# An adaptive layer-norm block on one core: the first stage in a new order of work

## What was changed

Stage one in another order.

All of stage one is laid out anew: what comes before the repeated part (`lead`), the repeated part (`slot`), and what comes after it are written out for each engine, each in an order of its own. Stage one's PSUM tiles get other banks. Values and attention of a sample stand four slots behind its convolution's slot instead of one and two, and TensorE runs its slots only from t = 1 to 11; the rest stands in the lists before and after. The weights come in four pieces instead of three, the modulation's first two of six parts ahead of the others, and the tokens in six pieces instead of five, with one more before the taps. There are four banks for query products instead of two, and 11 of the 16 products stand behind the last sample's attention, around the slots' product, turning and norm. Eleven warm-up products remain at the start, with one later in the opening, and four before the experts. The waits are named anew with their helpers; the arithmetic stays.

```diff
@@ -46,13 +46,13 @@
 
 
 SETUP_PARTS, SETUP_W = columns([
-    ("ident", P), ("c_t", NS), ("slot_t", S), ("vec", 17), ("pad", 3), ("wmod", 6 * D),
-    ("w_in", 2 * I), ("conv_w", G * CG), ("d_wq", D), ("mask_j", H), ("mask_r", HPC),
+    ("ident", P), ("c_t", NS), ("slot_t", S), ("vec", 17), ("pad", 3), ("wmod_a", 2 * D),
+    ("w_in", 2 * I), ("wmod_b", 4 * D), ("d_wq", D), ("mask_j", H), ("mask_r", HPC), ("conv_w", G * CG),
     ("fc_t", IC * D), ("out_t", IC * D), ("cproj", IC * D), ("d_wk_t", D), ("d_wv", D), ("d_wo", D), ("c_wq", D),
     ("c_wo", D)])
 
-SETUP_LOADS = (0, SETUP_PARTS["w_in"][0], SETUP_PARTS["fc_t"][0], SETUP_W)
-X_LOADS = (0, 1, 4, 6, 10, NS)
+SETUP_LOADS = (0, *(SETUP_PARTS[n][0] for n in ("w_in", "wmod_b", "fc_t")), SETUP_W)
+X_LOADS = (0, 1, 2, 4, 6, 10, NS)
 XRES_LOADS = (0, 4, 8, NS)
 LATE_PARTS, LATE_W = columns([
     ("c_wk", D), ("c_wv", D), ("e_g_t", S), ("e_b_t", S), ("e_b2_t", S)])
...
-        hn_ps = bank(0, T)
-        av_ps = bank(0, HPC, S)
-        s_ps = bank(1, HC, T)
+        hn_ps = bank(7, T)
+        p_ps = bank(1, IC, T)
+        gate_ps = bank(3, IC, T)
+        conv_ps = bank(4, IC, T)
         hT_ps = bank(2, TT, I)
-        out_ps = bank(2, T)
-        conv_ps = bank(3, IC, T)
-        y_ps = bank(3, TT, D)
-        p_ps = bank(4, IC, T)
-        pT_ps = bank(4, TT, HS)
-        yT_ps = bank(4, T)
-        gate_ps = bank(5, IC, T)
-        x1_ps = bank(6, TT, D)
-        n2_ps = bank(6, T)
-        v_ps = bank(7, TT, D)
+        y_ps = bank(4, TT, D)
+        yT_ps = bank(5, T)
+        out_ps = bank(6, T)
+        x1_ps = bank(1, TT, D)
+        n2_ps = bank(5, T)
+        s_ps = bank(2, HC, T)
+        v_ps = bank(5, TT, D)
+        pT_ps = bank(0, TT, HS)
+        av_ps = bank(7, HPC, S)
+
+        moda_ps = bank(6, 2, NS)
+        modb_ps = bank(6, 4, NS)
+        slot_ps = bank(2, S)
+        fc_ps = bank(1, D)
+        key_ps = bank(6, HS)
+        outm_ps = bank(4, D)
+        bias_ps = bank(5, 6)
+
+        q_ps_of = [bank(n, T) for n in (6, 3, 1, 4)]
+        o_ps = bank(7, NS, S)
+        oT_ps = bank(7, 2, P)
+        eT_ps = bank(0, T)
 
...
         @block.sync
@@ -334,11 +341,13 @@
             load_x(1)
             load_setup(2)
             load_x(2)
+            load_setup(3)
+            load_x(3)
             load_xres(0)
             for b in range(NS):
                 spread_taps(b)
                 if b < 2:
-                    load_x(3 + b)
+                    load_x(4 + b)
                 if 2 <= b < 4:
...
-            pe.wait_ge(means_ok, 1)
-            keep_warm(11, 2, means[:, :])
-            pe.wait_ge(c_ready, 1)
-            pe.wait_ge(setup_in[0], 16)
-            for m in range(6):
-                ins = mm(ps[:, 1, m * NS:(m + 1) * NS], wmod[:, m, :], c_silu[:, :])
-            ins.then_inc(mod_mm, 1)
-            keep_warm(2, 2)
-
...
+            def attend(b):
+                wait(pe, ev["hn_ok"], b + 8)
+                wait(pe, ev["attm_ok"], b)
+                wait(pe, ev["v_ok"], b + 1)
+                for i in range(TT):
+                    for c in range(HC):
+                        j = slice(c * JC, (c + 1) * JC)
+                        ins = mm(av_ps[j], val[:, i, j], prob_t[:, i, c * P:(c + 1) * P], i == 0, i == TT - 1)
+                ins.then_inc(ev["av_mm"], 1)
 
...
             def slot(t):
-                if t == -2:
-                    gate(0)
+                if exists(t - 2):
+                    norm2_to_features(t - 2)
+                if exists(t - 1):
+                    project_mlp(t - 1)
+                if exists(t):
+                    inner_to_tokens(t)
+                    inner_product(t)
                 if exists(t + 3):
                     norm_to_features(t + 3)
-                if t == -3:
-                    pe.wait_ge(setup_in[1], 16)
-                    mm(bank(7, S), part("d_wq"), part("slot_t")).then_inc(slot_q_mm, 1)
-                    keep_warm(7, 2)
+                if exists(t - 1):
+                    residual_to_tokens(t - 1)
+                if exists(t - 2):
+                    scores(t - 2)
+                if exists(t - 4):
+                    values(t - 4)
+                if exists(t):
+                    project_out(t)
+                if exists(t + 2):
+                    gate(t + 2)
+                if exists(t):
+                    inner_to_features(t)
+                if exists(t - 3):
+                    prob_to_tokens(t - 3)
                 if exists(t + 1):
                     conv(t + 1)
-                if exists(t):
-                    project_mlp(t)
-                if exists(t + 2) and t > -2:
-                    gate(t + 2)
-                if t == NS - 1:
-                    query(0, 1)
-                if exists(t):
-                    residual_to_tokens(t)
-                if exists(t - 2):
-                    if t == LAST:
-                        query(7, 8, 9, 10)
-                    prob_to_tokens(t - 2)
-                if exists(t + 1):
-                    inner_to_tokens(t + 1)
-                if exists(t - 1):
-                    values(t - 1)
+                if exists(t - 4):
+                    attend(t - 4)
                 if exists(t + 3):
                     in_product(t + 3)
-                if t == -2:
-                    keep_warm(6, 2)
-                    more_setup()
-                    keep_warm(6, 2)
-                if exists(t + 1):
-                    inner_product(t + 1)
-                if t == NS - 1:
-                    query(2)
-                if exists(t - 2):
-                    attend(t - 2)
-                if t == NS - 1:
-                    query(3, 4)
-                if exists(t):
-                    norm2_to_features(t)
-                if t == NS - 1:
-                    query(5, 6)
-                if exists(t + 1):
-                    project_out(t + 1)
-                    inner_to_features(t + 1)
-                if exists(t):
-                    scores(t)
-
-            for t in range(FIRST, LAST + 1):
+
+            def lead():
+                modulation_first()
+                norm_to_features(0)
+                keep_warm(1, 0)
+                in_product(0)
+                slot_product()
+                norm_to_features(1)
+                gate(0)
+                modulation_rest()
+                in_product(1)
+                out_product()
+                norm_to_features(2)
+                gate(1)
+                key_product()
+                fc_means()
+                norm_to_features(3)
+                conv(0)
+                bias_products()
+                inner_to_tokens(0)
+                in_product(2)
+                gate(2)
+                inner_product(0)
+                project_out(0)
+                inner_to_features(0)
+                conv(1)
+                in_product(3)
+
+            pe.wait_ge(means_ok, 1)
+            keep_warm(11, 0, means[:, :])
+            lead()
+            for t in range(1, 12):
                 slot(t)
-
-
+            project_mlp(11)
+            norm2_to_features(10)
+            inner_to_tokens(12)
+            inner_product(12)
+            residual_to_tokens(11)
+            values(8)
+            gate(14)
+            scores(10)
+            norm_to_features(15)
+            conv(13)
+            attend(8)
+            inner_to_features(12)
+            prob_to_tokens(9)
+            project_out(12)
+            norm2_to_features(11)
+            in_product(15)
+            project_mlp(12)
+            inner_to_tokens(13)
+            inner_product(13)
+            values(9)
+            scores(11)
+            residual_to_tokens(12)
+            project_out(13)
+            inner_to_features(13)
+            conv(14)
+            attend(9)
+            prob_to_tokens(10)
+            gate(15)
+            project_mlp(13)
+            inner_to_tokens(14)
+            norm2_to_features(12)
+            inner_product(14)
+            residual_to_tokens(13)
+            values(10)
+            scores(12)
+            project_out(14)
+            inner_to_features(14)
+            prob_to_tokens(11)
+            conv(15)
+            attend(10)
+            project_mlp(14)
+            inner_to_tokens(15)
+            norm2_to_features(13)
+            inner_product(15)
+            values(11)
+            residual_to_tokens(14)
+            scores(13)
+            prob_to_tokens(12)
+            inner_to_features(15)
+            query(3)
+            project_out(15)
+            norm2_to_features(14)
+            project_mlp(15)
+            attend(11)
+            residual_to_tokens(15)
+            scores(14)
+            prob_to_tokens(13)
+            values(12)
+            query(1)
+            query(0)
+            norm2_to_features(15)
+            attend(12)
+            scores(15)
+            values(13)
+            prob_to_tokens(14)
+            attend(13)
+            values(14)
```

(224 more changed lines are left out.)

793 lines of the change are left out of this document (490 added, 303 removed).

## What the kernel has to compute

```python
mod = (_silu(L0_c) @ L0_wmod).reshape(16, 6, 1, -1)      # sa, ca, ga, sb, cb, gb
h = _layernorm(x) * (1 + ca) + sa
p = h @ in_proj_w.T; h, gate = p[..., :I], silu(p[..., I:])        # I = 256
h = (causal_grouped_conv(h, conv_w) + conv_b) * gate
m = silu(_layernorm(h) @ fc_w.T + fc_b) @ cproj_w.T + cproj_b
x = x + ga * ((m + h) @ out_w.T)
h = _layernorm(x) * (1 + cb) + sb
o = slots + mha(slots, h, h)                             # 16 slots, 16 heads
o = o + expert(_layernorm(o))                            # 16 experts, 128 -> 512 -> 128
x = x + gb * mha(h, o, o)                                # queries: h @ c_Wq
```

## The kernel as it stood

| | before |
|---|---|
| median of 3 runs | 256.63 us (256.48 to 256.67) |
| the profiled execution, its own time | 257.5 us |
| its span in the trace | 255.4 us |
| TensorE (PE) busy | 239.6 us, 94% |
| its weight loads (PEld) | 190.8 us, 75% |
| VectorE (DVE) busy | 188.4 us, 74% |
| ScalarE (ACT) busy | 138.3 us, 54% |
| GpSimd (POOL) busy | 102.2 us, 40% |
| granted TensorE clock, mean | 0.997 |
| share of PE in the chain of work that ended last | 79% |

### One profiled run, no edit

One profiled execution on the slowest core, in us unless ns is written; L12 is line 12 of the kernel. 1 busy time (PEld: TensorE's weight loads), 2 busy tenths in 40 slices (PEclk: granted clock), 3 DMA queues, 4 the chain that ended last, 5 costly groups with the idle time before them and its releaser, 6 DMA issues.

```text
span 255.4 us, 5355 instructions
## 1 busy us (share of the span) xinstructions
PE 239.6 (94%) x1808; PEld 190.8 (75%) x1808; DVE 188.4 (74%) x634; ACT 138.3 (54%) x344; POOL 102.2 (40%) x204
## 2 busy tenths in 40 slices
PE   7889999999999999999999989778999989999983
PEld 7887667877877887787788757555556878888862
DVE  2557678988888898898789788532564299999980
ACT  2222446655754755575485445575354437777862
POOL 2112345434522533452344034100100149999982
PEclk9999999999999999999999999999999999999998
DMA  7794775586468539647751899000000001111111
GB/s 209 259 359 180 247 263 228 202 302 240 190 234 300 192 133 325 214 163 291 274 192 57 274 231 360 4 0 0 0 4 4 0 0 36 49 42 64 44 42 61
DMA packets 16155, 40.02 MB, mean 157 GB/s; under 512 B 1792, under 2 KB 4096, under 8 KB 14592
## 3 DMA queue, kind: packets, MB, share of 16 engines
q1 hardware_dynamic: 16128, 39.69, 44.9%
HBM read 20.71 MB, written 2.10 MB: 89 GB/s over the span
## 4 chain that ended last, share of the span: by engine, by line
PE 79%; DVE 6%; ACT 5%; issue 3%; DMA 3%; POOL 2%; SPq 0%; POOLq 0%; DVEq 0%; ACTq 0%
PE ps L604 63%; PE ps L607 15%; DMA x_in<-x_tok 3%; POOL rs L377 1%; ACT h_all L468 1%; DVE st L1004 1%; DVE ug L1171 1%; DVE work L1203 1%; ACT L493 1%; DVE work L1031 0%; ACT sw L548 0%; ACT prob_t L479 0%; DVE prob L1213 0%; ACT prob_t L576 0%; ACT val L519 0%
## 5 line engine op out<-in xcount | busy, mean ns | idle before, releaser
L604 PE MATMUL ps<-work,sw 128*128 128x256 f32 x192 | 50.4, 386 | 0.8 <-ACT work L456 0.7
L607 PE MATMUL ps<-sw,work 128*128 128x128 f32 x258 | 45.6, 280 | 1.8 <-DVE work L1220 0.8
L375 POOL TENSOR_TENSOR ve<-mv,eps 128x2 f32<-128x2 f32 x32 | 6.3, 197 | 95.0 <-DVE mv L1010 85.5
L607 PEld LDWEIGHTS ps<-sw,work 128*128 128x128 f32 x258 | 30.6, 141 | 14.3 <-DVE work L1055 4.4
L604 PEld LDWEIGHTS ps<-work,sw 128*128 128x128 f32 x192 | 33.8, 190 | 5.0 <-ACT work L456 1.2
L456 ACT ACTIVATE work<-ps,mod 128x256 f32<-128x256 f32 x16 | 9.0, 565 | 44.1 <-PE ps L604 40.9
L377 POOL TENSOR_TENSOR rs<-ve,half_neg 128x2 f32<-128x2 f32 x32 | 22.3, 697 | 2.5
L604 PE MATMUL ps<-w,sw 128*32 128x256 f32 (+1 forms) x384 | 21.4, 348 | 0.2
L414 POOL TENSOR_TENSOR work<-k_t,sw 128x256 f32<-128x256 f32 x16 | 9.8, 617 | 23.3 <-DVE k_t L1187 22.7
L604 PE MATMUL ps<-sw 128*128 128x128 f32 (+1 forms) x134 | 18.3, 276 | 0.0
L604 PEld LDWEIGHTS ps<-sw 128*128 128x128 f32 x134 | 17.0, 192 | 1.8 <-issue 1.4
(11 more groups left out here) (136 smaller groups left out, 536.2 us busy)
## 6 DMA issues: line engine op xcount, KB each, us to landing
w<-p SPq DMA_DIRECT2D x64, 257.5 KB, 2.5
w<-e_w SPq DMA_DIRECT2D x6, 1024.0 KB, 5.1
wg<-e_wg SPq DMA_DIRECT2D x4, 1024.0 KB, 5.2
out<-xres SPq DMA_DIRECT2D x16, 128.0 KB, 1.7
w<-e_w SPq DMA_DIRECT2D x1, 1280.0 KB, 8.9
xres<-x_feat SPq DMA_DIRECT2D x2, 512.0 KB, 6.5
xres<-x_feat SPq DMA_DIRECT2D x1, 1024.0 KB, 6.3
x_in<-e_b SPq DMA_DIRECT2D x4, 256.0 KB, 5.0
```

The lines of the kernel that those rows point to most:

```text
L375: nc.gpsimd.tensor_tensor(ve[:, :], mv[:, :, 1], eps[:, :], ALU.add).then_inc(ve_ok, 1)
L604: return nc.tensor.matmul(dst, lhs, rhs, start=first, stop=last)
L607: return nc.tensor.transpose(dst, src, ident)
```

## Expected

The prediction took TensorE to bound the repeated part, with gains mainly at the two ends. It summed 256.6 - 0.5 (repeated part) - 2 (opening) - 4.5 (end) = 249.6 us, between 245.5 and 253.5 us.

## Measured

The edit saved 5.0% of the run time.

The changed kernel takes 243.35 us (median of 4 runs, 242.57 to 245.16), the kernel before 256.56 us beside it (4 runs, 256.29 to 256.67): a ratio of 0.9495, with a 95% interval of 0.9455 to 0.9535. That is 13.2 us less, nearly twice what was forecast. Some executions of a kernel fall into a slower state: ratios here are of the fast ones alone, medians and ranges of all.

A forecast was written before the change was run, and what follows sets the result against it.

The forecast's parts named there:

- the two ends: Opening and end of stage one, where TensorE idles or runs useless products: said to hold what can be won.
- the term for the repeated part: Repeated part, TensorE busy 36.00 of 36.00 us: only small stalls between unlike products to win, -0.5 us, give or take 2.
- The opening: Before the first convolution: smaller first weights piece and later bias products start the pipeline about 2 us earlier, capped by bytes.
- The end: Last convolution to first expert products: attention, values and 11 queries fill most of 4.1 us idle and replace little filler, -4.5 us.
- The strongest way to the other side: Repeated part: new order adds a wait, 0.5 us in each of 16 samples, 8 us, about 258 us; chance of slower 0.10.
- The smaller rival: At the start: fewer warm-up products could lower the granted clock, then 1.00; no size or chance of its own given.

## Afterwards

### Why the prediction was wrong

The direction was right, and so were TensorE as the bound and the two ends as places of gain; the sum of three terms, 7 us, was too small by nearly half, and 243.35 us lies below the range of 245.5 to 253.5 us. The step that failed most is the term for the repeated part.

The main cause of the gain is that TensorE, which bounds all of stage one, now does the same useful products with 14.7 us less of everything else between them (in the two profiled executions): 5.3 us less idle time (9.3 to 4.0 us up to the first expert products), about 5.7 us of useless products left out, and 3.7 us of closer steps, net of a lower clock in the opening. Neither of the two parts that were tried alone on the old order gave any of it: without the opening's useless products the kernel took 258.21 us and with seven queries moved behind the slots' product 257.70 us, against 256.7 to 256.8 us. Taken out of the changed kernel, parts do cost time: all queries in front of the slots' product 6.1 us, though that is more than the change had moved; the old pieces of the loads 1.2 us and twenty useless products put back into the opening 1.5 us, with ranges that overlap (1.9 and 2.4 us by the traces). The deeper pipeline and the other banks weren't tried alone, so how the gain divides between the parts of the order isn't shown.

1. The repeated part was to give 0.5 us, give or take 2. This term was mis-sized most. TensorE was busy without a gap, so only stalls between unlike products were left to win, as the prediction said; but they shrank enough to bring a sample from 9.03 to 8.77 us, 3.1 to 3.6 us over 12 to 14 samples. The step that failed was to take a new order's effect on these stalls as noise. The whole stretch from the first to the last convolution got 7.6 us shorter, about 4.5 us when the work that moved behind it (point 3) is counted in, 4 us more than forecast; 0.65 us of it was idle time. Setting attention and convolution apart again made a sample 8.91 us: 0.15 of the 0.26 us come from these two narrow products standing together, so that the weights change their width once less. The other 0.11 us are open.

2. The opening was to give 2 us, capped by the bytes that have to come before the first convolution. The first convolution starts 3.2 us earlier, 17.51 us for 20.72, at nearly the same DMA share (0.79 for 0.82) and without a wait ahead of it in either trace, so the bytes weren't the cap at 2 us. The reason given was half right: the smaller piece of weights, with two of the six modulation parts, lands earlier (ScalarE starts on the condition vector in it at 4.07 us instead of 5.47), yet in both traces ScalarE first modulates rows at 8.40 us, because VectorE now does the condition vector's gate, which the modulation needs, behind sample 1's statistics. What the pieces bring are those statistics, at 6.50 us instead of 8.76; with the old pieces of the loads under the new order the first convolution came 1.9 us later. The rest is that useful products of samples 0 and 1 stand where useless ones stood: with twenty useless products put back between them, it came 2.4 us later.

3. The end was to give 4.5 us: most of the idle time and a few useless products. By start times it is 3.9 us from the last convolution to the experts. But the deeper pipeline (values and attention of sample b in slot b+4 instead of b+1 and b+2) puts two attentions, two values products, one scores product and one turning behind the last convolution that stood ahead of it; by their steps in the trace, 2 x 0.59 + 2 x 0.44 + 0.86 + 0.22, an estimate of 3.1 us. So that end was tightened by about 7 us, and a part of it shows as a last convolution that comes 10.8 us earlier. The idle time there fell from 5.8 to 1.2 us; 3.4 us of it had been three waits of TensorE for ScalarE's copies of queries, which the prediction didn't name and of which none is left. Two readings of the prediction were off: it had 11 queries go under the slots' norm, but nine stand behind the slots' product where four stood already; and it took the useless products there to be about as long as the idle time, but ten of 0.22 us are 2.2 us. With all of the queries put in front of the slots' product, the kernel took 249.47 us: of what was taken out again, their place is the largest piece.

4. The strongest way to the other side was a new wait in each sample. There is none: from the first to the last convolution TensorE is busy 122.45 of 122.45 us. The smaller rival, a lower granted clock at the start, did come: 0.81 from 9 to 18 us. It took back about 1.6 us, an estimate from the twenty useless products put back (4.4 us of them made the way to the first convolution 2.8 us longer at a clock of 1.00), far less than the order gave.

### What to carry to other kernels

When one engine is busy all the time, count what of that is useless products and small stalls before calling the stretch closed: here the two were 9.4 of 14.7 us. A product that fills an idle gap is free only while the gap is there, so taking it out, or moving real work into its place, paid here only together with an order that had work ready; test such parts on both the old and the new order, since one of the two tests can show nothing, as the two on the old order did here. Work that nobody waits for, such as the queries, belongs under a chain of waits, with enough banks that it doesn't wait there itself: eight queries in two banks took 4.99 us, six in four banks 2.79 us.

### What the runs showed of the hardware that wasn't expected

- In the repeated part weight loads were hidden behind products where the width of the weights stayed the same, and not where it changed: the load engine stood idle for 0.41 us at the first group behind a convolution (32 columns) and for 0.17 us behind attention (64). The product that meets the change takes longer: the input product 0.97 us from start to start behind attention and 1.06 us behind the convolution, the turning of the second norm (n2) 0.27 us behind attention and 0.21 us behind the input product. The Trainium skill's page "TensorE: Matmul & The Clock Gate", section "Step-by-step: what each phase is for", says that TensorE pulls weight loads ahead of running products where rows don't conflict or the load goes to a background buffer. The trace agrees for products of one width (weight loads busy 29.62 us of 36 us in which the products never stop) and not at these changes.
- TensorE's clock fell behind stretches with waits, at the end and in the opening. With all queries in front of the slots' product, TensorE idled 2.77 us, ran a turning and four useless products at its full rate, and then two expert groups took 1.94 and 1.91 us instead of 1.06 us, at a granted clock of 0.50. In the opening of the changed kernel it was 0.81 from 9 to 18 us, behind waits of 1.33 and 0.45 us, and 1.00 with twenty useless products put back. The same page of the Trainium skill, section "What's actually happening", says that the clock gate follows how busy the array has been and has two rates, 1.2 and 2.4 GHz; the doubled times agree.
- The granted clock in the rows can miss this: in the old order without the opening's useless products the window from 9 to 18 us has 1.00, while the input and gate products in it took 3.75 us for 1.89 us. The length of a known group was the safer reading there.
